# The zeroing of the experts' scratch rows: 65 partitions with 2048-byte pieces in place of 128 partitions with 1720-byte pieces

## The chip, the core and the metric

The kernel runs on one core of a Trainium2 chip. The core has a matmul engine (TensorE, "PE" in the profile, with its weight loads as "PEld"), VectorE ("DVE"), ScalarE ("ACT"), GpSimd ("POOL") and SyncE ("SP"), which here only issues DMAs; 16 DMA engines move the data. Each engine runs its own list of instructions in order and waits on semaphores. The metric is the device time of one execution in microseconds; the kernel before has a median of 869.23 us over three runs.

## What is computed

```python
x = x + attn_a(layernorm(x))   # linear attention, 16 heads, chunks of 64, x: (4, 512, 256)
x = x + ffn(layernorm(x))      # shared expert + top 2 of 8 experts, I = 176
x = x + attn_b(layernorm(x))   # causal softmax attention with position factors
x = x + ffn(layernorm(x))      # the same weights as the first ffn
# ffn: out = silu(x Wg') * (x Wu') Wd' (shared) + sum over the 2 chosen experts of weight * expert(x)
```

## The kernel before

The four batch entries of 512 tokens go one after the other through attention A and the shared expert (`attention_a(b)`, `shared(b)` for b = 0 to 3). While an entry passes the shared expert its tokens are routed, and each normalized token row is scattered twice, once for each chosen expert, into a scratch tensor in HBM, `xsd`. That tensor has `XROWS` = 8 x 2048 + 128 = 16512 rows of `XROW` = 260 floats (256 values and 4 of bookkeeping), a region of 2048 rows for each expert. After the last entry `experts(0)` reads 39 blocks of 128 rows out of it. The second half of the kernel does the same with attention B and `experts(1)`.

A block of 128 rows may reach past the rows that were written, so the whole of `xsd` is set to zero once, at the start, by three DMAs that SP issues (line 589, the **fill**). They read from `zeros`, which is the on-chip tile `rowb` (128 partitions x 512 floats, set to zero by GpSimd at line 746), again and again, and write 16512 x 260 x 4 = 17.17 MB. Each adds 16 to the semaphore `l_fill`.

The order of SP's queue around the fill is: constants, the first entry's rows, all weights (the experts' last, lines 517 and 521), then the three fills, then `spill(0)` (line 527, which stores the first entry's rows to HBM) and the load of the third entry's rows into the freed buffer (line 602).

Two places wait until all three fills have landed (`l_fill` at 48), both in the second entry (b = 1). GpSimd waits in `attention_a(1)` after the masks of chunk 0 and ahead of `rows_out(0)`, whose scatters (line 661) write the first entry's rows into `xsd`:

```python
if b == 1:
    if c == 0:
        pool.wait_ge(l_fill, 48)
    rows_out(0, (2 * c, 2 * c + 2))
```

VectorE waits in its `attention_a(1)` ahead of `scores_out(1)` (line 1255), because from then on `scores_at` uses the tile `zeros` as room for scores, so the fill must have read it:

```python
if b == 1:
    dve.wait_ge(l_fill, 48)
scores_out(1)
```

Behind `scores_out(1)` in VectorE's list stand the copies of the attention state (line 1262) that TensorE's matmuls of line 1658 read. In entries 2 and 3 the same instructions run with no such wait, which makes entry 2 a comparison for entry 1.

Of the kernel before, what the change touches and what calls it, by code (L numbers as in the profile page):

```python
# [16 lines left out]
P = 128  # L17
B, L, D = 4, 512, 256
# [16 lines left out]
NBT = NBK + 1  # L35
XROW = D + 4
XROWS = E * REGION + P
IH = I // 2
GU_W = 2 * KD * 2 * I
EX_W = GU_W + 2 * 2 * D  # L40
# [92 lines left out]
def build(nc, x_in, wqk, wv_t, wo_t, fmap, vecs, qkv_t, out_t, rows_b, gu_t, down_t, consts, sel_in, out):  # L133
    ctx = ExitStack()
    with ctx:
# [3 lines left out]
        def sem(name):  # L139
            return ctx.enter_context(nc.semaphore(name))  # L140
# [56 lines left out]
        zeros = rowb[:, :, :].rearrange("p a n -> p (a n)")  # L197
# [81 lines left out]

        xsd = nc.dram_tensor("xsd", (XROWS, XROW), F32, kind="Internal").ap()  # L280
        ytd = nc.dram_tensor("ytd", (2 * TOK + NBK * P, D), F32, kind="Internal").ap()
# [27 lines left out]
        def dn_part(w, e, hl):  # L309

            return w[0:IH, e * EX_W + GU_W + hl * 2 * D:e * EX_W + GU_W + (hl + 1) * 2 * D]

# [9 lines left out]
        for e in range(E):  # L322
# [3 lines left out]
            pieces.append((dn_part(ex_raw, e, 1), dn_part(w_ex, e, 0), dn_part(w_ex, e, 1), None))  # L326
            loads.append(down_t[s:s + I, :].rearrange("(i p) o -> p i o", p=IH))
        FIRST_B = len(pieces)
# [31 lines left out]
        l_fill = sem("l_fill")  # L360
# [150 lines left out]
        def _(sp):  # L511
            def load(i):
                to = pieces[i][0]
                if is_gu(i):
                    to = to.rearrange("p (k g n) -> p k g n", k=KD, g=2)
                    for k in range(KD):
                        sp.dma_start(to[:, k], loads[i][k * P:(k + 1) * P]).then_inc(l_pc[i], 16)
                else:
                    if FIRST_EX <= i < FIRST_B:
                        to = to.rearrange("p (i n) -> p i n", i=2)  # L520
                    sp.dma_start(to, loads[i]).then_inc(l_pc[i], 16)
# [33 lines left out]
            def blocks_in(f):  # L555
# [3 lines left out]
                for j in range(NBK):  # L559
                    if j % 4 == 0:  # L560
                        _, row = nc.values_load_multi_w_load_instructions(
                            rowt[0:1, j:j + 4], engines=[mybir.EngineType.SP], min_val=0, max_val=XROWS - P,
                            skip_runtime_bounds_check_because="the table is clamped to the last block of rows")
# [19 lines left out]
            sp.dma_start(x_of(1), rows(x_in[1])).then_inc(l_x[1], 16)  # L583
            for i in range(FIRST_EX, FIRST_B):
                load(i)
            n = XROWS * XROW // P
            fill = xsd.rearrange("r c -> (r c)").rearrange("(p n) -> p n", p=P)
            for i in range(3):
                sp.dma_start(fill[:, i * (n // 3):(i + 1) * (n // 3)].rearrange("p (a c) -> p a c", c=430),
                             zeros[:, None, 0:430].broadcast_to([P, n // 3 // 430, 430])).then_inc(l_fill, 16)  # L590

            for b in range(B):
                if b == B - 1:
# [181 lines left out]
        def _(act):  # L775
# [6 lines left out]
            def high_part(i):  # L782
                src, hi, _, factor = pieces[i]
                act.wait_ge(l_pc[i], loaded(i))
                if factor is None:
                    nc.scalar.copy(hi, src).then_inc(w_hi, 1)
                else:
                    nc.scalar.activation(hi, src, ACT.Copy, scale=vec[:, factor:factor + 1]).then_inc(w_hi, 1)
# [116 lines left out]
            def experts(f):  # L905
# [4 lines left out]
                def h_high(j):  # L910
                    act.wait_ge(x_th, f * NBK + j + 1)
                    if j >= 2:
                        act.wait_ge(x_dn, f * NBK + j - 1)
                    nc.scalar.copy(hT[0:IH, j % 2, 0], bank[0:IH, 4 + j % 2, 0:2 * P].rearrange("p (i n) -> p i n", i=2)  # L914
                                   ).then_inc(x_hh, 1)
# [114 lines left out]
        def _(dve):  # L1030
# [133 lines left out]
            def tstep(ins, wait=True):  # L1164

                tb[0] += 1
                ins.then_inc(s_tb, 1)
                if wait:
                    dve.wait_ge(s_tb, tb[0])
# [7 lines left out]
            def tables_of_blocks(f):  # L1177
# [14 lines left out]
                tstep(nc.vector.scalar_tensor_tensor(rowf[:, :], ej[0:1, :], float(REGION), aj[0:1, :], ALU.mult, ALU.add))  # L1192
                nc.vector.tensor_scalar(rowt[:, :], rowf[:, :], float(XROWS - P), None, ALU.min).then_inc(s_row, 1)
                nc.vector.tensor_scalar(ewt[:, :], ej[0:1, :], float(E - 1), float(EX_W), ALU.min, ALU.mult).then_inc(s_row, 1)
# [176 lines left out]
            def experts(f):  # L1371
# [5 lines left out]
                def h_low(j):  # L1377
                    dve.wait_ge(x_hh, f * NBK + j + 1)
                    nc.vector.tensor_tensor(hT[0:IH, j % 2, 1], bank[0:IH, 4 + j % 2, 0:2 * P].rearrange("p (i n) -> p i n", i=2),  # L1379
                                            hT[0:IH, j % 2, 0].bitcast(F32), ALU.subtract).then_inc(x_hl, 1)  # L1380

# [180 lines left out]
        def _(pe):  # L1562
# [241 lines left out]
            def experts(f):  # L1804
# [20 lines left out]
                def h_turned(j):  # L1825
# [3 lines left out]
                    for i in range(2):  # L1829
                        ins = nc.tensor.matmul(bank[0:IH, 4 + j % 2, i * P:(i + 1) * P], hx[:, j % 2, i * IH:(i + 1) * IH],  # L1830
                                               ident, start=True, stop=True, is_transpose=True)
# [19 lines left out]
                for j in range(NBK):  # L1851
                    if j % 4 == 0:
                        _, got = nc.values_load_multi_w_load_instructions(
                            ewt[0:1, j:j + 4], engines=[mybir.EngineType.PE], min_val=0, max_val=(E - 1) * EX_W,
                            skip_runtime_bounds_check_because="the table is clamped to the last expert")
                        weights.update({j + i: got[i] for i in range(4)})
                    up(j, weights[j])
                    if j + 2 < NBK:
                        x_turned(j + 2)
                    if j >= 1:  # L1860
                        down(j - 1, weights[j - 1])
                    h_turned(j)
                down(NBK - 1, weights[NBK - 1])

            def attention_b(b):
# [46 lines left out]
                def scores_by_query(tau, n, between=0):  # L1912

                    if n == 0:
                        pe.wait_ge(l_st[tau % NSL], st_done(b, tau))
                    if tau == n == 0:
                        pe.wait_ge(s_rx, 2 * (B + b))
                        pe.wait_ge(s_qb, 4 * b + 2)
                    o = [ring(("scores", tau, n))]
                    unread(o[0], between)  # L1920
                    masks(o[0], diagonals(QUERY_JOBS[n]))
                    o.append(ring(("scores", tau, n + 1)))
                    masks(o[1], diagonals(QUERY_JOBS[n + 1]))
                    for i in range(len(QUERY_JOBS[n])):
                        for a in range(2):
                            _, qt, c = QUERY_JOBS[n + a][i]
                            part = slice(64 * a, 64 * a + 64)
                            ins = nc.tensor.matmul(bank[:, o[a], c:c + (qt + 1) * P],  # L1928
                                                   stack[part, tau % NSL, 1, qt * P:(qt + 1) * P],
                                                   stack[part, tau % NSL, 0, 0:(qt + 1) * P], start=False, stop=True,  # L1930
                                                   skip_group_check=True)
                            if i == len(QUERY_JOBS[n]) - 1:
                                ins.then_inc(s_x, 1)
# [238 lines left out]
```

## Time and profile before

| | us |
|---|---|
| median of 3 runs | 869.23 |
| lowest, highest | 867.27, 873.85 |
| the profiled execution | 872.84 |
| its span, first to last instruction | 871.1 |

The profile gives for each engine its busy time as a share of the span (PE 87%, DVE 65%, ACT 46%, POOL 32%), and the span in 40 slices of 21.8 us with the busy tenths of each engine, the TensorE clock that was granted and what the DMA engines moved. An engine's share says how full it is, not whether it sets the end; for that the waits and the timeline around one place are read.

### The profile page before, as it was taken

The numbers are of one execution on the slowest core, as the hardware profiler recorded it, in microseconds if no ns is written. First come the engines' busy times: TensorE is split into PE (matmuls) and PEld (weight loads), VectorE is DVE, ScalarE is ACT, GpSimd is POOL, SyncE is SP. The second block draws the span as 40 slices with busy tenths as digits, with TensorE's granted clock in tenths as the row PEclk, the third lists the DMA queues.
The fourth block names the chain that finished last, engine by engine and source line by source line (L and its number), as shares of the span: only waits on it lengthen the run. The fifth ranks groups of instructions, "written<-read, shape, count | busy, mean of one in ns | idle before, by whom it ended". The sixth has DMA issues, their size and how long they took to land.

```text
span 871.1 us, 16815 instructions
## 1 busy us (share of the span) xinstructions
PE 759.5 (87%) x5616; PEld 560.5 (64%) x5616; DVE 569.5 (65%) x1730; ACT 402.0 (46%) x900; POOL 275.6 (32%) x381
## 2 busy tenths in 40 slices
PE   6889699898889999988899988988899989799980
PEld 5768568677667889654457444854475446598970
DVE  5677577677565666468657773877488736655546
ACT  3655446457324555226634462547354542255540
POOL 2110523223332434214513342244225312334430
PEclk9999999999989999989999998999999999999995
DMA  9999503003013333325004510172005200433328
GB/s 288 284 265 261 161 14 98 2 25 122 14 62 93 110 111 111 115 64 180 25 1 125 167 49 1 49 226 68 1 21 151 73 2 7 153 111 117 111 77 292
DMA packets 61451, 91.58 MB, mean 105 GB/s; under 512 B 8120, under 2 KB 46008, under 8 KB 61368
## 3 DMA queue, kind: packets, MB, share of 16 engines
q1 hardware_dynamic: 54168, 71.23, 28.8%
q0 software_dynamic: 6816, 18.75, 6.7%
q8 instruction: 48, 0.79, 0.4%
q10 hardware_dynamic: 384, 0.52, 0.3%
q14 instruction: 35, 0.29, 0.1%
HBM read 36.60 MB, written 41.29 MB: 89 GB/s over the span
## 4 chain that ended last, share of the span: by engine, by line
PE 40%; DVE 11%; issue 9%; POOL 5%; ACT 4%; DMA 3%; SPq 0%; POOLq 0%; DVEq 0%; ACTq 0%
PE bank L1581 7%; PE bank L2003 5%; PE bank L1820 4%; POOL ytd L695 4%; PE bank L1601 4%; PE bank L1840 4%; PE bank L1928 3%; PE bank L1983 2%; PE bank L1771 2%; PE bank L1888 2%; DVE mx L1439 1%; DMA big<-ks 1%; PE bank L1961 1%; DVE xb L1211 1%; PE bank L1830 1%
## 5 line engine op out<-in xcount | busy, mean ns | idle before, releaser
L695 POOL DMA_INDIRECT ytd<-ys,ydest x78 | 74.8, 959 | 132.4 <-ACT ys L921 129.3
L1820 PE MATMUL bank<-w_ex,xT 128*128 x468 | 94.8, 338 | 3.3 <-DVE xT L1374 1.7
L661 POOL DMA_INDIRECT xsd<-xf,sidx x64 | 63.5, 992 | 93.2 <-DVE sidx L1153 72.0
L1820 PEld LDWEIGHTS bank<-w_ex,xT 128*128 128x128 f32 x468 | 73.2, 188 | 9.3 <-issue 8.3
L1601 PE MATMUL bank<-ident 128*128 128x512 bf16 x318 | 79.2, 387 | 0.0
L1840 PE MATMUL bank<-w_ex,hT 88*128 x468 | 76.1, 298 | 2.5 <-ACT hT L914 2.2
L1581 PE MATMUL bank<-xt,w_sg 128*128 128x512 f32 x288 | 74.1, 407 | 4.6 <-ACT xt L780 4.6
L1840 PEld LDWEIGHTS bank<-w_ex,hT 88*128 88x128 f32 x468 | 60.6, 190 | 11.2 <-issue 9.8
L1581 PEld LDWEIGHTS bank<-xt,w_sg 128*128 128x128 f32 x288 | 53.1, 191 | 20.3 <-ACT xt L780 5.6
L649 POOL TENSOR_TENSOR rstd<-vl,cst 128x2 f32<-128x2 f32 x32 | 24.3, 761 | 124.7 <-DVE vl L1039 124.7
L1379 DVE TENSOR_TENSOR hT<-bank,hT 88x256 fp32r<-88x256 f32 x78 | 32.8, 420 | 44.4 <-ACT hT L914 44.4
L964 ACT ACTIVATE work<-bank 128x512 f32<-128x512 f32 (+1 forms) x96 | 45.2, 526 | 26.7 <-PE bank L1983 26.7
L1983 PE MATMUL bank<-big 64*128 64x512 f32 (+3 forms) x256 | 42.3, 368 | 8.7 <-ACT qk L964 5.5
L1771 PE MATMUL bank<-w_sd,big 128*128 128x256 f32 x288 | 42.7, 304 | 8.0 <-DVE big L1336 8.0
L780 ACT CAST xt<-bank 128x512 fp32r<-128x512 f32 x32 | 17.2, 589 | 69.7 <-PE bank L1569 69.0
L670 POOL TENSOR_SCALAR_AFFINE_SELECT work<-work 128x512 f32<-128x512 f32 x32 | 20.1, 636 | 91.2 <-ACT work L851 91.1
L929 ACT ACTIVATE work<-bank 128x176 f32<-128x176 f32 x78 | 24.8, 317 | 51.3 <-PE bank L1820 51.2
L1601 PEld LDWEIGHTS bank<-ident 128*128 128x128 bf16 x318 | 28.5, 99 | 31.0 <-issue 3.0
L1400 DVE TENSOR_TENSOR work<-bank,work 128x176 f32<-128x176 f32 x78 | 26.6, 342 | 33.0 <-ACT work L929 33.0
L921 ACT COPY ys<-bank 128x256 f32<-128x256 f32 x78 | 29.1, 373 | 39.8 <-PE bank L1840 39.8
L1437 DVE TENSOR_REDUCE mx<-bank 128x1 f32<-128x512 f32 x64 | 41.1, 684 | 8.0 <-PE bank L1928 6.5
L1581 PE MATMUL bank<-xt,w_feat 128*128 128x512 f32 x192 | 44.6, 391 | 1.6 <-DVE w_feat L1520 1.6
(232 smaller groups left out, 1815.3 us busy)
## 6 DMA issues: line engine op xcount, KB each, us to landing
xsd<-rowb SPq DMA_DIRECT2D x3, 5590.0 KB, 49.1
xg<-xsd SPq DMA_DIRECT2D x78, 130.0 KB, 2.2
yg<-ytd SPq DMA_DIRECT2D x5, 1024.0 KB, 6.5
big<-edge SPq DMA_DIRECT2D x32, 128.0 KB, 2.8
big<-xt SPq DMA_DIRECT2D x64, 64.0 KB, 2.1
big<-ks SPq DMA_DIRECT2D x56, 64.0 KB, 2.2
xd<-xb SPq DMA_DIRECT2D x6, 512.0 KB, 3.2
ex_raw<-in_gu_t SPq DMA_DIRECT2D x16, 176.0 KB
```

Of the source, the lines that this page charges most:

```text
L661: pool.indirect_dma_start(xsd, bass.IndirectOffsetOnAxis(sidx[:, n % 2, j, t:t + 1], 0), xf[:, t, :], None).then_inc(l_sc, 16)
L695: pool.indirect_dma_start(ytd, bass.IndirectOffsetOnAxis(ydest[:, j:j + 1], 0), ys[:, j % NYS, :], None).then_inc(l_ys[j % NYS], 16)
L964: nc.scalar.activation(probs_at(tau, a)[:, c:c + n], bank[:, NQB + (tau * NJ + y) % NKB, 0:n], ACT.Exp, scale=DK ** -0.5).then_inc(s_e, 1)
L1379: nc.vector.tensor_tensor(hT[0:IH, j % 2, 1], bank[0:IH, 4 + j % 2, 0:2 * P].rearrange("p (i n) -> p i n", i=2), hT[0:IH, j % 2, 0].bitcas ...
L1437: nc.vector.tensor_reduce(mx[:, n, 3:4], src, AX_X, ALU.max).then_inc(s_xf, 1)
L1581: ins = nc.tensor.matmul(dst, weight(a, k), xt[:, c, k, :], start=(n == 0), stop=(n == 3 * KD - 1))
L1601: nc.tensor.matmul(bank[:, o, :], ident16[:, :], ident16[:, None, :].broadcast_to([P, 4, P]), start=True, stop=True, skip_group_check=True)
L1771: ins = nc.tensor.matmul(bank[:, t // 2, (t % 2) * D:(t % 2 + 1) * D], hs[:, 2 * i + a, t * P:(t + 1) * P], w_sd[:, c, i, :], start=(i == ...
L1820: ins = nc.tensor.matmul(bank[:, 2 + j % 2, 0:2 * I], xT[:, j % 2, a, k, :], w_ex[:, bass.ds(w + (c * KD + k) * 2 * I, 2 * I)], start=(n = ...
L1840: ins = nc.tensor.matmul(bank[:, 6 + j % 2, 0:D], hT[0:IH, j % 2, a, i, :], w_ex[0:IH, bass.ds(w + GU_W + (c * 2 + i) * D, D)], start=(n = ...
L1983: ins = nc.tensor.matmul(bank[:, o[a], c:c + L - kb * P], stack[part, tau % NSL, 0, kb * P:(kb + 1) * P], stack[part, tau % NSL, 1, kb * P ...
L2003: ins = nc.tensor.matmul(bank[row:row + 32, 7, kb * P:L], vp[:, kb, 2 * u + odd, 2 * a:2 * a + 2, :], probs_at(odd, place)[:, c0 + c:c0 + ...
```

## The change

The scratch tensor is seen as 65 equal parts in place of 128, one for each of 65 partitions of `zeros`. Each part is 16512 x 260 / 65 = 66048 floats = 129 pieces of 512 floats (2048 bytes), and each of the three DMAs writes 43 of them per partition, that is 65 x 43 = 2795 pieces. Before, a part was 33540 floats = 78 pieces of 430 floats (1720 bytes), 26 for each DMA, that is 128 x 26 = 3328 pieces. The bytes written, the number of DMAs, the semaphore and all waits are the same.

```diff
+FILL_ROWS = 65
...
-            n = XROWS * XROW // P
-            fill = xsd.rearrange("r c -> (r c)").rearrange("(p n) -> p n", p=P)
+            fill = xsd.rearrange("r c -> (r c)").rearrange("(p a c) -> p a c", c=L, p=FILL_ROWS)
+            n = fill.shape[1] // 3
             for i in range(3):
-                sp.dma_start(fill[:, i * (n // 3):(i + 1) * (n // 3)].rearrange("p (a c) -> p a c", c=430),
-                             zeros[:, None, 0:430].broadcast_to([P, n // 3 // 430, 430])).then_inc(l_fill, 16)
+                sp.dma_start(fill[:, i * n:(i + 1) * n, :], zeros[0:FILL_ROWS, None, :].broadcast_to([FILL_ROWS, n, L])
+                             ).then_inc(l_fill, 16)
```

## Rows read from the trace of the kernel before

**Rows 1.** The page: 40 slices of the span, TensorE, granted clock, DMA.

```profile
PE   6889699898889999988899988988899989799980
...
PEclk9999999999989999989999998999999999999995
DMA  9999503003013333325004510172005200433328
```

**Rows 2.** The waits between 90 and 100 us: us in total, times, longest.

```profile
POOL xsd L661 <- DMA xsd<-rowb: 4.5, 1, 4.5
...
PE bank L1658 <- DVE kvm L1262: 3.4, 1, 3.4
DVE qk L1255 <- DMA xsd<-rowb: 2.5, 1, 2.5
```

**Rows 3.** Timeline of SP's DMA issues: start us, us, engine line op, count.

```profile
22.52 0.56 SPq L521 DMA_DIRECT2D ex_raw<-in_down_t  x1
...
25.89 35.18 SPq L589 DMA_DIRECT2D xsd<-rowb  x3
73.91 10.11 SPq L527 DMA_DIRECT2D xd<-xb  x1
97.01 0.38 SPq L602 DMA_DIRECT2D xb<-in_x  x1
```

**Rows 4.** Timeline of DVE, TensorE and POOL in entry 1.

```profile
95.73 0.69 DVE L1255 TENSOR_TENSOR qk<-bank,cst 128x512 f32<-128x512 f32 x1 [2.51 <-DMA xsd<-rowb]
...
89.76 0.98 PE L1634 MATMUL bank<-big,ks 32*128 32x256 f32 x24 [0.75 <-DVE work L1255]
...
97.40 0.71 PE L1658 MATMUL bank<-qk,kvm 128*128 128x128 f32 x4 [3.42 <-DVE kvm L1262]
...
96.00 1.18 POOL L661 DMA_INDIRECT xsd<-xf,sidx  x1 [4.50 <-DMA xsd<-rowb]
...
115.38 0.72 POOL L649 TENSOR_TENSOR rstd<-vl,cst 128x2 f32<-128x2 f32 x1 [4.55 <-DVE vl L1039]
```

**Rows 5.** Timeline of TensorE and POOL at the same places of entry 2.

```profile
151.95 0.98 PE L1634 MATMUL bank<-big,ks 32*128 32x256 f32 x24 [0.75 <-DVE work L1255]
...
156.39 0.71 PE L1658 MATMUL bank<-qk,kvm 128*128 128x128 f32 x4 [0.81 <-DVE kvm L1262]
...
173.04 0.72 POOL L649 TENSOR_TENSOR rstd<-vl,cst 128x2 f32<-128x2 f32 x1 [6.96 <-DVE vl L1039]
```

**Rows 6.** Stretches: busy us, then granted clock, DMA share of 16 engines, GB/s.

```profile
30.00:32.00 2.00, 1.18 (x26) 0.86 (x19) 1.35 (x3) 1.97 (x4) 0.00 (x0) 1.00 1.04 355
32.00:88.00 56.00, 51.49 (x479) 41.85 (x483) 41.11 (x118) 30.50 (x57) 8.07 (x12) 1.00 1.06 263
855.00:858.00 3.00, 0.00 (x0) 0.00 (x0) 1.85 (x4) 0.00 (x0) 0.00 (x0) 0.50 1.05 399
865.00:867.00 2.00, 0.00 (x0) 0.00 (x0) 1.97 (x6) 0.00 (x0) 0.00 (x0) 0.50 0.98 346
...
94.00:96.00 2.00, 0.00 (x0) 0.00 (x0) 0.27 (x1) 0.00 (x0) 0.00 (x1) 1.00 0.34 116
...
98.00:100.00 2.00, 1.93 (x26) 1.80 (x28) 0.43 (x2) 1.02 (x3) 1.82 (x4) 0.63 0.98 252
100.00:102.00 2.00, 2.00 (x44) 1.57 (x36) 1.29 (x2) 0.00 (x0) 1.70 (x2) 0.51 0.47 166
```

**Rows 7.** DMA packets of the stretch 855 to 858 us, loads in 2048-byte pieces.

```profile
DMA packets 607, 1.20 MB, mean 399 GB/s; under 512 B 23, under 2 KB 23, under 8 KB 607
```

**Rows 8.** Timeline of DVE: first use of the third entry's rows.

```profile
121.07 0.74 DVE L1034 BATCH_NORM_STATS2 st<-xb 128x6 f32<-128x256 f32 x2
```

## The prediction

> **What bounds the kernel now.** I read the page first [rows 1]. TensorE is busy eight or nine tenths nearly everywhere, so it carries the time, and DMA traffic matters only where TensorE waits for it. One stretch stands out: the first four slices have the DMA engines at nine tenths or more and the fifth at five. The fill falls in there, and in the fifth slice (87 to 109 us) TensorE's busy tenths drop to 6, as low as in the first slice and lower than in any other but the last. So the question is whether anything waits at the fill's end.
>
> The waits of 90 to 100 us answer it [rows 2]: GpSimd waits 4.5 us for `xsd<-rowb`, VectorE 2.5 us, and TensorE 3.4 us for the `kvm` that VectorE makes just after. The timeline shows the chain [rows 4]: VectorE starts line 1255 at 95.73 us, right at the release, TensorE resumes at 97.40 us, GpSimd's first scatter at 96.00. From 94 to 96 us TensorE does nothing [rows 6]. So the fill ends on the path, by a little.
>
> What the wait costs in all comes from entry 2, where the same instructions run without it. The matmuls of line 1634 start at 89.76 us in entry 1 and 151.95 in entry 2: an offset of 62.19 us before the wait. GpSimd's line 649 after it starts at 115.38 and 173.04 us, 57.66 apart [rows 4, 5]. Entry 1 loses 62.19 - 57.66 = **4.5 us** between the two. Part of that is the wait, part its echo: after the idle time the granted clock is 0.63 in 98 to 100 us and 0.51 in 100 to 102 [rows 6], that is, near the lower level of 1.2 GHz. This 4.5 us is the most that any faster fill can give back. A slower fill has no such limit: all three engines stand behind it, so each further microsecond is a microsecond of the kernel.
>
> **The change, part by part.** Bytes, DMAs, semaphores and waits stay. SP issues three instructions before and after; its 35.18 us for them [rows 3] is the queue pushing back, and nothing that SP does next is due before `spill(0)` at 73.91. That store and the load behind it queue after the fill and move with its end. The load was issued at 97.01 us and its rows are first used at 121.07 [rows 3, 8], far past the wait, and that use moves by the same amount. I cost both at nothing; they are covered as long as spill and load together take less than the 24 us between, whatever the fill's end is.
>
> The pieces get fewer and longer, 8385 of 2048 bytes for 9984 of 1720. What counts is the DMA engine with the most work, and 128 is divisible by 16 where 65 is not. Before: 8 partitions x 26 pieces x 3 = 624 pieces, 1.073 MB, on each engine. After: if whole partitions are dealt, the fullest engine has at least 5, so 5 x 43 x 3 = 645 pieces, 1.321 MB, **23% more bytes**, while at least three of 16 engines have less or nothing. The Trainium skill ("DMA: Bandwidth & Descriptors", "Why a DMA increments its semaphore by 16 and not by 1") states that a DMA from this queue uses the largest number of engines up to 16 that divides the outer sizes: 13 here, with 5 partitions each. By that rule the sum would be the same as the one below.
>
> Price per engine. From 32 to 88 us nothing but the fill moves: 263 GB/s with the engines busy throughout (share 1.06) [rows 6], that is 16.4 GB/s for each and 105 ns for a piece. 624 x 105 ns = 65.5 us, which back from 95.7 us puts its effective start at 30.2 us; the weights' last loads are issued at 22.52 to 25.9 [rows 3] and run until then. The time after the change depends on what sets the 105 ns, and the trace has no such transfer, so I bound it.
>
> - Lower end: pieces at the rate of the unhindered loads with 2048-byte pieces, 399 GB/s at share 1.05 [rows 6, 7], 23.75 GB/s for a busy engine, 86 ns. 645 x 86 ns = 55.5 us, end at 85.7 us, 10 us early, of which 4.5 count.
> - The same 105 ns for a longer piece: 645 x 105 = 67.7 us, end 97.9, +2.2 us.
> - The same bytes per second for each engine: 1.321 MB / 16.4 GB/s = 80.5 us, end 110.7, **+15.0 us**.
> - Upper end: the 65 source partitions reach only half of what 128 reach, so 263 / 2 = 131 GB/s, 131 us, +65 us.
>
> I take the third. In its first 2 us the fill ran at 355 GB/s (share 1.04, 81 ns a piece) and then at 263 [rows 6]: pieces are stretched by something behind the engines, and a stretched piece with 19% more bytes is most likely stretched in proportion. It is also the value nearest to the row of the very same transfer. To it comes the clock: TensorE's idle stretch grows from some 3 to some 18 us, and already the short one was followed by about 3.4 us at about the lower level; I add 1 us. Sum: 872.84 (the profiled execution; span 871.1) + 15 + 1 = 888.8 us. That execution lies 3.6 us above the median of the runs, so against the median it is **885 us**.
>
> **Rivals.**
>
> 1. *The total is the limit, not the engine.* If the 263 GB/s are what the HBM side takes from any number of engines, fewer engines still move it: 13 at 86 ns could offer 309 GB/s. The fill takes 65 us again, the end moves by 0 to 2 us: 869 to 872. For it speaks the fall from 355 to 263 while the engines stayed busy; against it, that a limit on outstanding pieces of each engine gives the same fall.
>
> 2. *The other side: long, even pieces are not stretched.* If the memory side works in aligned blocks, pieces of 1720 bytes (26.9 times 64) leave a broken block at nearly every seam, and pieces of 2048 none. In the trace aligned traffic is not stretched: the output stores of 865 to 867 us, in 1024-byte pieces, ran at 346 GB/s with share 0.98 [rows 6]. Those are short bursts, though, and the fill too was fast for its first 2 us. Then each piece takes 86 ns, the fill ends at 85.7 us, both waits vanish and TensorE keeps its clock: 869.2 - 4.5 = 864.7 us. It decides as soon as a piece takes under 65.5 / 645 = 102 ns; full 4.5 us from about 94 ns. The skill ("DMA: Bandwidth & Descriptors", "How a descriptor splits into AXI transactions") has pieces that start off a 256-byte boundary cost extra beats, which speaks for this rival.
>
> 3. *The source side narrows.* Before, the 16 engines read from 128 partitions; now from 65. If partitions share read paths and 65 reach half of 16, each path giving what one free engine takes, 8 x 23.75 = 190 GB/s: 17.17 MB in 90.4 us, end at 120.6, +25 us, with the clock 895 us. Nothing in the trace before is a long transfer out of half the partitions, so it is neither borne out nor refuted. The Trainium skill ("SBUF — State Buffer", "Door 1: The DMA port swizzle") states just this: partitions 0 to 63 lie on 8 of 16 ports, with 196 GB/s measured against 328 for 128. By its 196 GB/s the fill would take 88 us, an estimate from that page. The rule speaks against the change; it is my main reason to lengthen the upper side.
>
> 4. *The change does nothing*: the pieces are cut or joined on the way to the engines and dealt evenly. 869 us.
>
> **How the numbers follow.** Forecast (+8 to +20 us, likeliest 885): 0.41. Rival 1: 0.13. Rival 2: 0.20. Rival 3 (over +20): 0.23. Rival 4: 0.03. One percent, 8.7 us, is about what this kernel's measurement can tell from no change. Faster by more is beyond the 4.5 us that there are to win: 0.02, for scatter alone. Within 1%: rivals 1, 2, 4 less that, 0.34. Slower: forecast and rival 3, 0.64. The range must take in rival 2 at 864.7 and most of rival 3 at 895: 864 to 897. The slower cases alone span 877 to 897.
>
> **What would show it.** In the profile after: line 1255's wait for `xsd<-rowb` from 2.5 to about 17 us, line 661's from 4.5 to about 19, TensorE idle from about 94 to 112 us, and everything later shifted by one amount. The fill's stretch shows its rate: the forecast wants about 214 GB/s with a DMA share of about 0.81 to 0.86 (13 busy of 16), rival 1 263 GB/s, rival 2 over 300 with the waits gone, rival 3 190 or less. A share near 1.0 would say that the deal over engines is not what I think. Pieces of about 125 ns on 13 engines bear out the forecast, 86 ns rival 2. I am wrong if the waits shrink, or if the end moves by other than the fill's end.

## The result, and the profile after

The changed kernel takes 907.03 us (median of 4 runs, 901.68 to 910.61) against 869.67 us before: a ratio of 1.041, 95% interval 1.036 to 1.046, slower by 37 us. The forecast was 885 us in a range of 864 to 897. The direction was right, the size was short by more than half.

First the stretches of the kernel after (columns as in [rows 6]):

```profile
32.00:80.00 48.00, 43.12 (x410) 34.20 (x411) 34.00 (x108) 23.02 (x44) 8.09 (x12) 1.00 0.81 207
83.00:85.00 2.00, 2.00 (x14) 1.80 (x14) 1.96 (x4) 1.86 (x4) 0.00 (x0) 1.00 0.24 67
120.00:125.00 5.00, 0.00 (x0) 0.00 (x0) 0.00 (x0) 0.00 (x0) 0.00 (x0) 0.50 0.07 24
130.00:138.00 8.00, 7.40 (x101) 6.02 (x97) 3.09 (x7) 2.36 (x6) 5.04 (x6) 0.50 0.26 94
```

The first row is the forecast's picture: a DMA share of 0.81 is 13 of 16 engines (0.8125), and 207 GB/s stand beside the 214 that the forecast had. The second and third rows are what it did not have: a hole at 83 to 85 us, in which the share falls to 0.24, and a tail from 120 to 125 us, in which a share of 0.07 is about one engine of 16 (0.0625) that works alone. It moves 24 GB/s there, as much as an unhindered engine (23.75 in the prediction), so the late engine is not slow by itself. The granted clock is 0.50 (1.2 GHz) in that tail and still until 138 us, though TensorE works again from 127.

The DMA packets of 32 to 80 us of the same kernel:

```profile
DMA packets 4851, 9.96 MB, mean 207 GB/s; under 512 B 15, under 2 KB 15, under 8 KB 4846
```

The mean piece takes share x 16 engines x stretch / packets = 0.81 x 16 x 48 us / 4851 = 128 ns (this sum is used for every run below).

The waits of 90 to 130 us, to be held against [rows 2]:

```profile
POOL xsd L662 <- DMA xsd<-rowb: 33.8, 1, 33.8
...
PE bank L1659 <- DVE kvm L1263: 32.7, 1, 32.7
DVE qk L1256 <- DMA xsd<-rowb: 31.8, 1, 31.8
```

All three waits grew by 29.3 us, as one. And the timelines of VectorE and GpSimd (lines have moved by one), against [rows 4, 5]:

```profile
125.77 0.69 DVE L1256 TENSOR_TENSOR qk<-bank,cst 128x512 f32<-128x512 f32 x1 [31.78 <-DMA xsd<-rowb]
...
148.28 0.72 POOL L650 TENSOR_TENSOR rstd<-vl,cst 128x2 f32<-128x2 f32 x1 [4.56 <-DVE vl L1040]
...
205.98 0.72 POOL L650 TENSOR_TENSOR rstd<-vl,cst 128x2 f32<-128x2 f32 x1 [6.96 <-DVE vl L1040]
```

The fill ends 125.77 - 95.73 = **30.0 us** later. At the next landmark the kernel is 148.28 - 115.38 = 32.9 us late, in entry 2 still 205.98 - 173.04 = 32.9. The span ends 908.9 - 871.1 = 37.8 us later; the last 4.9 us come after entry 2. The interval of the measured ratio is 32 to 40 us, so it holds the 32.9 us as well as the 37.8.

### The profile page after: what moved, and what is told of

It is laid out like the page before. It is cut to its first block, busy times and chain, and to the rows that moved or that the text cites. A ratio compares the mean times of both kernels' runs of the same rounds, so it can differ in the third digit from the quotient of the medians.

```text
span 908.9 us, 16815 instructions
## 1 busy us (share of the span) xinstructions
PE 769.7 (85%) x5616; PEld 566.3 (62%) x5616; DVE 568.7 (63%) x1730; ACT 401.9 (44%) x900; POOL 276.5 (30%) x381
## 4 chain that ended last, share of the span: by engine, by line
PE 39%; DVE 11%; issue 9%; POOL 4%; ACT 4%; DMA 3%; SPq 0%; POOLq 0%; DVEq 0%; ACTq 0%
PE bank L1582 7%; PE bank L2004 5%; PE bank L1821 4%; POOL ytd L696 4%; PE bank L1602 4%; PE bank L1841 3%; PE bank L1929 3%; PE bank L1772 3%; PE bank L1984 2%; PE bank L1889 2%; DVE mx L1440 1%; DMA big<-ks 1%; PE bank L1962 1%; DMA yg<-ytd 1%; DVE xb L1212 1%
## 5 line engine op out<-in xcount | busy, mean ns | idle before, releaser
L1602 PE MATMUL bank<-ident 128*128 128x512 bf16 x318 | 81.5, 396 | 0.0
L2004 PE MATMUL bank<-work,vp 128*32 128x512 f32 (+3 forms) x256 | 48.5, 496 | 0.0
```

The source lines that it names most:

```text
L1602: nc.tensor.matmul(bank[:, o, :], ident16[:, :], ident16[:, None, :].broadcast_to([P, 4, P]), start=True, stop=True, skip_group_check=True)
L2004: ins = nc.tensor.matmul(bank[row:row + 32, 7, kb * P:L], vp[:, kb, 2 * u + odd, 2 * a:2 * a + 2, :], probs_at(odd, place)[:, c0 + c:c0 + ...
```

## Experiments

Theory B, the forecast's own picture: each engine is held to about 16 GB/s, wherever it reads. Ratios are against the kernel before, run on the same chip. Medians of different experiments come from different chips, on which the kernel before has medians from 869.67 to 878.02 us, so they are not compared with each other. In the diffs below names are replaced by their values, and the `.then_inc(l_fill, 16)` behind each DMA is left out, as are the waits, which are for 16 times the number of DMAs.

**Other source partitions (e1_parts_31_95).**

```diff
-zeros[0:FILL_ROWS, None, :]
+zeros[31:31 + FILL_ROWS, None, :]
```

> The changed kernel, with the 65 source partitions 31 to 95 in place of 0 to 64; same pieces, same addresses written. Theory B (13 engines in place of 16, each held to about 16 GB/s wherever it reads): nothing changes against the changed kernel, fill end near 125 us, about 907 us.

Measured: ratio 1.006 (1.002 to 1.010), median 879.9 us. Stretches and packets of 32 to 80 us:

```profile
32.00:80.00 48.00, 43.77 (x414) 34.91 (x415) 33.90 (x108) 23.37 (x43) 8.07 (x12) 1.00 0.85 320
82.00:85.00 3.00, 3.00 (x23) 2.81 (x22) 2.95 (x5) 2.78 (x5) 0.00 (x0) 1.00 0.27 83
90.00:95.00 5.00, 3.00 (x60) 2.25 (x54) 1.83 (x3) 2.28 (x5) 1.23 (x2) 1.00 0.08 27
...
DMA packets 7503, 15.37 MB, mean 320 GB/s; under 512 B 26, under 2 KB 26, under 8 KB 7498
```

Same count of engines, same pieces, same addresses written; only the source partitions moved by 31, and the rate went from 207 to 320 GB/s, the piece from 128 to 87 ns. Theory B falls. The fill still landed late, at 96.3 us, with a wait of 3.3 us on VectorE's side. The tail is there too (share 0.08 at 90 to 95 us). The low share at 82 to 85 us is another thing than the hole of the changed kernel. SP's issues show it:

```profile
25.55 37.22 SPq L590 DMA_DIRECT2D xsd<-rowb  x3
73.73 13.51 SPq L528 DMA_DIRECT2D xd<-xb  x1
```

The third fill had been issued by 25.55 + 37.22 = 62.8 us and the share stayed at 0.85 until 80. At 82 most engines are done with the fill, and the issue of the store behind it lasts until 87.2.

**64 partitions on all 16 engines (e2_64_parts_16_engines)**, and **16 partitions (e10_16_partitions)**. All bytes are cleared, with 64 x 129 and 16 x 522 pieces and the rest by small DMAs:

```diff
+body = 64 * 129 * L          # e10: 16 * 522 * L
+fill = flat[0:body].rearrange("(p a c) -> p a c", c=L, p=64)
+for i in range(3):
+    sp.dma_start(fill[:, i * 43:(i + 1) * 43, :], zeros[0:64, None, :].broadcast_to([64, 43, L]))
```

> All 17.17 MB from partitions 0 to 63 in 2048-byte pieces (three DMAs of 64 x 43 pieces, and the last 129 pieces by two small DMAs). 64 is divisible by 16, so all engines have the same 516 pieces. Theory A: every piece about 150 ns, no engine ahead, 516 x 150 ns = 77 us, end at about 108 us, DMA share near 1.0 at 215 to 220 GB/s, time about 885 us. Theory B: 16 engines are as good as before, end at or before 96 us, 865 to 870 us.

> The fill from partitions 0 to 15 alone: 16 engines, one partition each, three DMAs of 16 x 174 pieces of 2048 bytes and 33 pieces by a fourth. 
Measured: 1.027 (1.018 to 1.037) for 64 partitions, VectorE released at 115.5 us; 983.26 us in a single run for 16, with waits of 101.7 and 99.7 us and the release at 203.8. The stretches, first of 64 partitions, then of 16:

```profile
32.00:80.00 48.00, 42.15 (x399) 33.28 (x400) 32.61 (x107) 21.62 (x41) 7.90 (x12) 0.96 0.98 199
```

```profile
60.00:80.00 20.00, 18.65 (x103) 13.61 (x103) 16.50 (x64) 10.19 (x16) 3.00 (x4) 1.00 0.94 101
...
DMA packets 975, 2.01 MB, mean 101 GB/s; under 512 B 0, under 2 KB 0, under 8 KB 974
```

The engines are busy nearly throughout (share 0.98 and 0.94) and deliver 199 and 101 GB/s against 400 from 128 partitions (below): 162 and 308 ns a piece against 86. The first 64 partitions are worth half, the first 16 a quarter. So the count of engines is not the cause of the slow pieces. Theory A's direction and order of size hold, but its prices were low: it had 150 ns and an end at 108 us for 64 partitions, and an end near 190 us for 16. Under "Door 1: The DMA port swizzle" the Trainium skill's page "SBUF — State Buffer" has 196 GB/s for partitions 0 to 63 and 104 for 0 to 15; the traces agree within 3%, here for reads out of the on-chip memory. For 128 partitions, where the prediction quotes 328 GB/s from there, the run below measured 400.

**128 partitions with 2048-byte pieces (e3_128_parts_2048, and again with more rounds e11_128_parts_again).** 128 x 65 pieces in three DMAs and 65 pieces in a fourth:

```diff
+body = P * 65 * L
+for lo, hi in ((0, 22), (22, 44), (44, 65)):
+    sp.dma_start(fill[:, lo:hi, :], zeros[:, None, :].broadcast_to([P, hi - lo, L]))
+sp.dma_start(flat[body:XROWS * XROW].rearrange("(p c) -> p c", c=L), zeros[0:65, :])
```

> All 128 partitions and 2048-byte pieces: three DMAs of 128 x 22, 22 and 21 pieces, and 65 pieces by a fourth. Theory A with aligned pieces unhindered: 520 pieces x 84 ns = 44 us, end at about 75 to 80 us, both waits gone, time about 865 us. If the memory side caps the total at the 263 GB/s of before: end at 96 us, time 869 us, pieces about 125 ns with a tail as before.

> The kernel with 128 partitions and 2048-byte pieces once more, with five rounds, to tell a gain under one percent. The fill is off the path, so 3 to 5 us are saved in entry 1; later stretches at the lower clock took part of it back in the first profile. Time 3 to 5 us under the kernel before if they do not, ratio 0.994 to 0.996; 1.000 if they always do.

```profile
32.00:66.00 34.00, 29.62 (x321) 22.24 (x322) 23.54 (x72) 16.15 (x31) 8.09 (x12) 0.95 1.05 400
...
DMA packets 6656, 13.61 MB, mean 400 GB/s; under 512 B 32, under 2 KB 32, under 8 KB 6652
```

400 GB/s, 86 ns a piece, no fill wait left in the profile. The memory side does not cap the total at 263 GB/s. The time moved little: 0.996 (0.992 to 1.000) and 0.998 (0.994 to 1.001). These intervals reach from nothing to 7 and to 5 us saved, so they agree with the prediction's ceiling of 4.5 us but can't test it.

**What stretched the pieces of before: e5_start_8_off_64, e6_start_64_off_256, e7_1792_aligned.** The same as e3, shifted by 520 or 64 bytes, or with 128 x 74 pieces of 1792 bytes:

```diff
-fill = flat[0:body]
+fill = flat[130:130 + body]      # e5; e6: flat[16:16 + body], 4 bytes each
```

> As the run with 128 partitions and 2048-byte pieces, but every piece starts 520 bytes later, so it starts 8 bytes past a multiple of 64 (the first 520 bytes and the rest by two small DMAs). Theory C (the stretched pieces of before come from where they start): the long tail of before returns, about 260 to 290 GB/s, pieces 110 to 125 ns, fill end near 90 to 96 us, time 866 to 871 us. Theory D (they come from the length of 1720 bytes or from the addresses that the 16 engines write at the same time): 86 ns, 399 GB/s, end near 74 us, time about 866 us.

> The same with a start 64 bytes later instead: pieces start on multiples of 64 that are no multiples of 256. If whole 64-byte blocks are what counts: 86 ns, 399 GB/s, end near 74 us. If 256 counts: between that and the run shifted by 520 bytes.

> 128 partitions, 16 engines, pieces of 1792 bytes (7 x 256) that all start on multiples of 256, nearly the length of before. Theory C: 75 to 78 ns each, about 380 GB/s, 592 pieces in 46 us, end near 76 us, no wait, about 866 us. If the length or the number of pieces is what stretched them: 105 to 110 ns, 263 to 275 GB/s, end near 95 us, 869 us.

Packets of 32 to 66 us, in this order:

```profile
DMA packets 4202, 8.61 MB, mean 253 GB/s; under 512 B 16, under 2 KB 16, under 8 KB 4198
```

```profile
DMA packets 6207, 12.70 MB, mean 374 GB/s; under 512 B 32, under 2 KB 32, under 8 KB 6202
```

```profile
DMA packets 7528, 13.47 MB, mean 396 GB/s; under 512 B 32, under 2 KB 7524, under 8 KB 7524
```

The shift by 520 bytes alone takes 400 GB/s down to 253, lower than the kernel before [rows 6]; the shift by 64 bytes costs 6%; short aligned pieces cost nothing (75 ns for 1792 bytes). Theory C holds: where a piece starts, not its length, stretches it. The effect is even larger than expected for the shift by 520 bytes (139 ns a piece and a release at 101.4 us, expected 110 to 125 ns and 90 to 96 us). That the pieces of before were stretched by this is inferred: their starts are multiples of 1720 bytes, seven in eight of which are no multiple of 64. Ratios: 1.008 (1.005 to 1.012), 0.992 (0.988 to 0.996), 0.996 (0.992 to 1.001).

**13 engines with pieces of 1720 bytes (e4_104_parts_1720).**

```diff
+fill = xsd.rearrange("r c -> (r c)").rearrange("(p a c) -> p a c", c=430, p=104)
+for i in range(3):
+    sp.dma_start(fill[:, i * 32:(i + 1) * 32, :], zeros[0:104, None, 0:430].broadcast_to([104, 32, 430]))
```

> Pieces of 1720 bytes as before from 104 partitions (13 x 8), three DMAs of 104 x 32 pieces. 13 engines with 768 pieces each if the deal is by divisors of 16 and below. Theory A: the time follows from which engines meet in a group; if 8 neighbouring partitions go to each engine most pieces are paired, 126 ns each, 97 us, end near 127 us, time about 905 us; if the deal is as for 128 partitions, 73 to 107 ns, end 86 to 112 us. Theory B: 1720 / 16.4 = 105 ns, 81 us, end near 111 us, about 886 us. DMA share 0.81 either way if 13 engines work; near 1.0 if all 16 do.

Measured: 1.042 (1.033 to 1.052), VectorE released at 129.02 us.

```profile
32.00:80.00 48.00, 44.27 (x386) 35.01 (x387) 31.60 (x104) 19.69 (x37) 7.90 (x12) 0.82 0.77 191
```

The share says 13 engines at most, and although 104 partitions reach far past the first 64, the rate is 191 GB/s. The end at 129 us fits the case that neighbouring partitions go to one engine and the engines meet (127 us). The mean piece does not: 0.77 x 16 x 48 us / 5309 packets = 111 ns, where that case had 126. There is a hole again (share 0.62 at 72 to 80 us). These pieces are also stretched by where they start, as in the kernel before, and which engine read which partition is not in the trace. So this run bears out the count of engines, and its slow rate has no single cause shown.

**The seam between the DMAs (e9_one_dma).** The changed kernel with all 129 pieces in one DMA:

```diff
-            n = fill.shape[1] // 3
-            for i in range(3):
+            n = fill.shape[1]
+            for i in range(1):
```

> The changed kernel with the fill as one DMA of 65 x 129 pieces in place of three of 65 x 43. Theory A1 (one engine always shares its source path, about 150 ns a piece, and sets the end by itself): end again at 120 to 126 us, about 905 us. Theory A2 (the queue makes the other engines wait for the slow one at the seam of two DMAs, as the share of 0.24 at 83 to 85 us suggests, and that keeps the slow one from running alone and fast): no hole near 83 us, end at 112 to 118 us, about 895 to 899 us.

```profile
83.00:85.00 2.00, 2.00 (x11) 1.65 (x11) 1.96 (x4) 1.92 (x4) 0.00 (x0) 1.00 0.82 207
...
119.26 0.69 DVE L1256 TENSOR_TENSOR qk<-bank,cst 128x512 f32<-128x512 f32 x1 [24.36 <-DMA xsd<-rowb]
```

The hole is gone (share 0.82 at 83 to 85 us) and VectorE is released at 119.26 us, 6.5 us earlier; the median is 900.3 us (ratio 1.033, 1.025 to 1.042). The expectation for A2 had 112 to 118, for A1 120 to 126, so the end lies between both. One DMA in place of three is worth 6.5 us, but the hole is not the reason. The kernel of e8_warm_wait (below) issues the same three DMAs as the changed one, and its trace has no hole there and yet the late end:

```profile
83.00:85.00 2.00, 2.00 (x17) 1.93 (x16) 2.00 (x4) 1.86 (x4) 0.00 (x0) 1.00 0.81 212
...
125.13 0.69 DVE L1256 TENSOR_TENSOR qk<-bank,cst 128x512 f32<-128x512 f32 x1 [31.84 <-DMA xsd<-rowb]
```

The hole holds up the engines that are ahead (the share falls below 0.5 at 112 us in the changed kernel, at 108 in e8), not the last one. Counted from the 30.2 us of the prediction, the last engine's 645 pieces take 148 ns each in the changed kernel, 147 in e8 and 138 in e9. A possible reason is that with three DMAs each engine goes through its partitions three times, so that others meet it than with one; no run tests it.

**Both taken away (e12_31_95_one_dma).** Source partitions 31 to 95 and one DMA:

```diff
-sp.dma_start(fill[:, i * n:(i + 1) * n, :], zeros[0:FILL_ROWS, None, :]...
+sp.dma_start(fill[:, i * n:(i + 1) * n, :], zeros[31:31 + FILL_ROWS, None, :]...
```

> Source partitions 31 to 95 and the fill as one DMA of 65 x 129 pieces: both costs of the changed kernel taken away, with 13 engines and 2048-byte pieces left. Theory A: pieces of 84 to 88 ns, 320 GB/s, no hole near 83 us, 645 pieces in 56 us for the mean engine, end at 84 to 92 us, ahead of the first wait at 91 us, time at or up to 5 us under the kernel before. If the one late engine of the run with three DMAs (it ran until 96 us) was late by its own shared pieces and not by the seam: end at 94 to 96 us, waits as in the kernel before, time within 2 us of it.

```profile
32.00:80.00 48.00, 43.79 (x415) 34.83 (x408) 33.94 (x107) 23.37 (x43) 8.09 (x12) 1.00 0.85 322
80.00:84.00 4.00, 4.00 (x24) 3.49 (x23) 3.96 (x7) 3.56 (x7) 0.00 (x0) 1.00 0.58 215
84.00:88.00 4.00, 3.70 (x49) 3.36 (x47) 2.94 (x5) 3.56 (x10) 0.00 (x0) 1.00 0.28 91
```

No wait for the fill is left, the engines finish one after another with no hole, and the ratio is 0.992 (0.988 to 0.997): 13 engines are enough here, if they do not meet. GpSimd's first scatter starts at 91.36 us with no wait, so the fill ended at least 4.9 us earlier than with three DMAs (e1), which also had no hole between its fills. The landmark of [rows 4], and the same in entry 2:

```profile
111.10 0.72 POOL L650 TENSOR_TENSOR rstd<-vl,cst 128x2 f32<-128x2 f32 x1 [4.55 <-DVE vl L1040]
...
173.69 0.72 POOL L650 TENSOR_TENSOR rstd<-vl,cst 128x2 f32<-128x2 f32 x1 [8.68 <-DVE vl L1040]
```

The first comes 115.38 - 111.10 = 4.3 us earlier than before, close to the prediction's ceiling of 4.5. Between the two lie 62.6 us where the kernel before has 57.7, with a granted clock of 0.50 from 155 to 165 us: a loss of 4.9 us in a kernel that does not wait for the fill.

**The clock behind the wait (e8_warm_wait).** The changed kernel with matmuls that nobody reads in TensorE's wait:

```diff
                 state(2)
+                if b == 1:
+                    unread(2, 140)
                 state_products(1)
```

> The changed kernel, with 140 matmuls that nobody reads in TensorE's list of entry 1 where it waits for the fill, about 30 us of work in a wait of 32.7 us. If the lower clock after the wait costs the part of the 37 us that the fill's end (30 us) does not cover: granted clock 1.00 from 94 to 130 us, entry 1 after the wait 3 us shorter, time 3 to 5 us under the changed kernel, 902 to 905. If the rest has another cause: no change, about 907 us, or longer by what the matmuls overrun.

The stretch 94 to 124 us, of this kernel and then of the changed one, and the landmark of [rows 4] in this kernel:

```profile
94.00:124.00 30.00, 30.00 (x141) 13.52 (x138) 0.00 (x0) 0.00 (x0) 0.00 (x0) 1.00 0.50 127
...
144.80 0.72 POOL L650 TENSOR_TENSOR rstd<-vl,cst 128x2 f32<-128x2 f32 x1 [4.55 <-DVE vl L1040]
```

```profile
94.00:124.00 30.00, 0.71 (x4) 0.52 (x4) 0.00 (x0) 0.20 (x1) 0.00 (x0) 0.56 0.59 157
```

The clock stays at 1.00 in the wait, and the landmark comes at 144.80 in place of 148.28 us, 3.5 us earlier. Of this, 0.6 us is the fill's earlier landing (125.13 in place of 125.77) and 2.8 us the clock. For the whole time the run decides nothing. The ratio is 1.033 (1.026 to 1.041) against 1.041 (1.036 to 1.046) for the changed kernel, and the intervals overlap. A gain of 3 to 5 us, which is 0.3 to 0.6%, is neither shown nor excluded. The medians, 907.7 and 907.03 us, look equal but come from different chips, on which the kernel before has 875.8 and 869.67.

## Why the prediction was wrong

**What bounds the kernel, and that a later fill costs one for one: right.** All three waits grew by the same 29.3 us, and nothing between fill and landmark absorbed any of it.

**The cost of the moved store and load at nothing: right.** The store's issue took longer (31.36 us in place of 10.11) and ended before anything needed it; no new wait on either shows in the profile.

**The deal over engines: right.** Share 0.81, which is 13 engines, and so 5 partitions on each if they are dealt evenly; the deal itself is not in the trace. The Trainium skill's rule ("DMA: Bandwidth & Descriptors", "Why a DMA increments its semaphore by 16 and not by 1") gave 13 engines, and the share bears it out.

**The price of a piece: the number held, its reason did not.** Forecast 125 ns, measured 128. I took it by stretching the pieces of before in proportion to their bytes. So "pieces of about 125 ns on 13 engines", the forecast's sign of being right, came true without its mechanism: rival 3's 190 GB/s on 13 engines are 140 ns, too near to be told apart by it. The forecast's 105 and 125 ns also leave out the share of 1.06, which its 86 ns includes; by the sum used here they are 111 and 132 ns.

**The step that failed: the term of the sum for the fill's end.** It held each of 13 equal engines to its bytes per second of before and gave every one the mean piece, 645 x 125 ns, end at 110.7 us, +15.0. Measured are +30.0 us. The engines are not equal, because they share source paths, and the end is that of the last one:

| part of the 30.0 us | us | from |
|---|---|---|
| 13 engines at the mean piece, as forecast | 15.0 | 110.7 - 95.7 |
| the last engine's pieces take longer than the mean | 8.6 | 119.3 (e9) - 110.7 |
| three DMAs in place of one; the reason is open | 6.5 | 125.8 - 119.3 |

The first row is the forecast's own figure and the others are differences to it, so the division between the first two is only as good as that figure. That the last engine shares its path more often than the others is inferred: its 645 pieces take 138 ns each in e9 where the mean is 0.82 x 16 x 48 us / 5014 packets = 126, and alone at the end it moves 24 GB/s. In the forecast's picture of equal engines there is no such term.

**The clock: mis-sized.** I added 1 us. By the first landmark it is 2.9 us, of which e8 gives back 2.8. A further 4.9 us come after entry 2, where the two kernels run the same instructions; the mean granted clock there is 0.97 before (231 to 846 us) and 0.96 after (264 to 883 us). One hundredth of about 615 us is of that size. Whether the change brings this part is open: a loss of the same size stands in the trace of e12, which has no wait for the fill, and the interval of the result does without it. So the clock cost 2.9 us in place of 1, and at most 7.8 in the profiled execution.

**The rivals.** Rival 3 named the mechanism, with 8 x 23.75 = 190 GB/s and +25 us; e2 measured 199 GB/s for its case. It had a chance of 0.23, and the range ended at 897 us, which cut off its upper part. I held the shared path for a matter of the page alone, since no transfer before runs out of half the partitions, and priced it for evenly loaded engines. Rival 2 had a true mechanism as well: aligned pieces are not stretched, and with 128 partitions (e3) or with 31 to 95 (e12) its fill off the path is what was measured. In this change the shared source paths outweighed it. Rival 1, a cap on the total at 263 GB/s, is refuted by e3. Rival 4 is refuted by the share.

## What to carry to other kernels

A DMA out of the on-chip memory should span all groups of partitions: moving 65 source partitions from 0 to 64 up to 31 to 95 made the same transfer 1.5 times as fast, and 16 busy engines on 64 partitions had half the rate of 16 on 128. Pieces should start on multiples of 64 bytes, better of 256; their length between 1792 and 2048 bytes did not matter. One DMA in place of three brought the end of an uneven fill forward in both pairs (e9, e12). And where a count of partitions is no multiple of 16, forecast the end of the last engine, not the mean.

## What the runs showed of the hardware that I had not expected

- Keeping TensorE busy in a wait kept its clock at 1.00 and saved 2.8 us behind the wait; whether any of it is left at the end of the kernel is not shown.
